# Second filter product of a message-passing layer split into two 64-row halves per chunk

## The edit

A second-filter product becomes two products with 64 contraction rows that accumulate into the same bank: `low` with rows 0-63 (start) and `high` with rows 64-127 (stop). `high` waits on a new semaphore until `low` of the same chunk is done. The order of issue is now low 1, high 0, (small products), high 1, first filter 0, 2, 1, low 2, first filter 3, low 3, high 2, low 0 of the next pair, high 3. The small products use the bank of chunk 2 instead of 3, so `low 2` waits for VectorE to have taken them; it stands ahead of the last first-filter product.

```diff
-        slot_a, slot_b = filt_ps[:, CHUNKS - 1, 0:P], filt_ps[:, CHUNKS - 1, P:2 * P]
+        slot_a, slot_b = filt_ps[:, CHUNKS - 2, 0:P], filt_ps[:, CHUNKS - 2, P:2 * P]
...
-                return nc.tensor.matmul(filt_ps[:, c, :], w2_sb[:, :], h[:, buf, c, :], start=True, stop=True)
+            def low(buf, c):
+
+                return nc.tensor.matmul(filt_ps[:, c, :], w2_sb[0:M, :], h[0:M, buf, c, :],
+                                        start=True, stop=False).then_inc(half_done, 1)
+
+            def high(buf, c, halves):
+
+                pe.wait_ge(half_done, halves)
+                return nc.tensor.matmul(filt_ps[:, c, :], w2_sb[M:P, :], h[M:P, buf, c, :],
+                                        start=False, stop=True).then_inc(filt_ready, 1)
...
+            def begin(g, buf):
 
                 pe.wait_ge(h_done, g + 1)
                 pe.wait_ge(filt_taken, TAKEN_CREDIT - 3 + CHUNKS * g)
...
+                low(buf, 0)
+
+            def third(b, p, g, last):
+
                 pe.wait_ge(filt_taken, TAKEN_CREDIT - 1 + CHUNKS * g)
...
+                low(p % 2, 2)
+
+            def pair(b, odd, p, last):
+
+                g = b * PAIRS + p
+                buf, ahead = p % 2, p + 2
+                more = not last or p + 2 < PAIRS
+                halves = CHUNKS * g
+
+                pe.wait_ge(filt_taken, TAKEN_CREDIT - 2 + CHUNKS * g)
+                low(buf, 1)
+                high(buf, 0, halves + 1)
+                if p in (SLOT_FIRST, SLOT_SECOND):
+
+                    pe.wait_ge(filt_taken, TAKEN_CREDIT - 1 + CHUNKS * g)
+                    slot(b, odd, p, last)
+                high(buf, 1, halves + 2)
+                if more:
+
+                    pe.wait_ge(z_taken, g + 2)
+                    pe.wait_ge(gauss_done, by_two(b, ahead))
+                    filter1(ahead, 0)
+                    filter1(ahead, 2).then_inc(z_ready, 1)
+                    filter1(ahead, 1)
+                third(b, p, g, last)
+                if more:
+                    filter1(ahead, 3).then_inc(z_ready, 1)
+                pe.wait_ge(filt_taken, TAKEN_CREDIT + CHUNKS * g)
+                low(buf, 3)
+                high(buf, 2, halves + 3)
+                if not last or p + 1 < PAIRS:
+                    begin(g + 1, 1 - buf)
+                high(buf, 3, halves + 4)
...
+            begin(0, 0)
```

More of the change, by code:

```diff
@@ L141, in gnn_kernel @@
         h_done = sem("h_done")
+        half_done = sem("half_done")
         filt_ready = sem("filt_ready")
@@ L606, in filter1 @@
                 return nc.tensor.matmul(z_ps[:, c, :], w1_sb[rows, :], gauss[rows, p % 4, t, :], start=True, stop=True)
-            def filter2(buf, c):
-                return nc.tensor.matmul(filt_ps[:, c, :], w2_sb[:, :], h[:, buf, c, :], start=True, stop=True)
+            def low(buf, c):
[5 more added lines that the diff above has]
+                                        start=False, stop=True).then_inc(filt_ready, 1)
             def transpose_x(b, to):
@@ L637, in slot @@
                     output(b + 1)
+            def begin(g, buf):
+                pe.wait_ge(h_done, g + 1)
+                pe.wait_ge(filt_taken, TAKEN_CREDIT - 3 + CHUNKS * g)
+                low(buf, 0)
+            def third(b, p, g, last):
+                pe.wait_ge(filt_taken, TAKEN_CREDIT - 1 + CHUNKS * g)
+                if p == SLOT_FIRST:
+                    pe.wait_ge(slot_done, slots_before(b) + 2 - last)
+                if p == SLOT_SECOND:
+                    pe.wait_ge(slot_done, slots_before(b) + 4 - 2 * last)
+                low(p % 2, 2)
             def pair(b, odd, p, last):
@@ L642, in pair @@
                 more = not last or p + 2 < PAIRS
-                pe.wait_ge(h_done, g + 1)
-                pe.wait_ge(filt_taken, TAKEN_CREDIT - 3 + CHUNKS * g)
-                filter2(buf, 0).then_inc(filt_ready, 1)
+                halves = CHUNKS * g
                 pe.wait_ge(filt_taken, TAKEN_CREDIT - 2 + CHUNKS * g)
-                filter2(buf, 1).then_inc(filt_ready, 1)
+                low(buf, 1)
+                high(buf, 0, halves + 1)
                 if p in (SLOT_FIRST, SLOT_SECOND):
-                    pe.wait_ge(filt_taken, TAKEN_CREDIT + CHUNKS * g)
+                    pe.wait_ge(filt_taken, TAKEN_CREDIT - 1 + CHUNKS * g)
                     slot(b, odd, p, last)
-                pe.wait_ge(filt_taken, TAKEN_CREDIT - 1 + CHUNKS * g)
-                filter2(buf, 2).then_inc(filt_ready, 1)
+                high(buf, 1, halves + 2)
                 if more:
@@ L659, in pair @@
                     filter1(ahead, 0)
+                    filter1(ahead, 2).then_inc(z_ready, 1)
                     filter1(ahead, 1)
-                    filter1(ahead, 2).then_inc(z_ready, 1)
+                third(b, p, g, last)
+                if more:
                     filter1(ahead, 3).then_inc(z_ready, 1)
                 pe.wait_ge(filt_taken, TAKEN_CREDIT + CHUNKS * g)
[L664 to L668, removed]
+                low(buf, 3)
[3 more added lines that the diff above has]
+                high(buf, 3, halves + 4)
             pe.sem_inc(filt_ready, FILT_CREDIT)
```

## What the kernel has to compute

```python
h = jnp.maximum(_layernorm(x, axis=-1), 0.0)
g = jnp.exp(coeff * diff * diff)                       # (i, j, 64), diff = distance - offsets
h_ij = ssp(jnp.einsum('bijg,fg->bijf', g, W1) + b1)    # first filter, K = 64
Wf = jnp.einsum('bijf,gf->bijg', h_ij, W2) + b2        # second filter, K = 128
rf = jnp.einsum('bjd,fd->bjf', r, Wa)
y = jnp.einsum('bjf,bijf->bif', rf, (Wf * A) * A)      # A = distances, r = h
y = ssp(jnp.einsum('bif,df->bid', y, Wd1) + bd1)
y = jnp.einsum('bid,ed->bie', y, Wd2) + bd2
out = x + y
```

## The kernel as it stood

| | before |
|---|---|
| median of three runs | 2970.64 us |
| profiled execution: its time / its span | 2962.24 / 2960.4 us |
| TensorE matmul busy | 2918.1 us, 99% |
| ScalarE busy | 2871.7 us, 97% |
| VectorE busy | 2706.1 us, 91% |
| GpSimd busy | 2529.4 us, 85% |
| DMA, two large queues, share of 16 engines | 61.7% + 36.0% |
| TensorE clock, mean share of full speed granted | 0.996 |

### Its profile

The page is one execution under the profiler, slowest core; times in us unless marked ns, Lnnn a source line. Parts: engine busy times, 40 slices in busy tenths (PEclk is TensorE's granted clock), DMA queues, the critical chain, the costliest instruction groups (busy, mean ns, idle before and its releaser), DMA issues.

```text
span 2960.4 us, 46174 instructions
## 1 busy us (share of the span) xinstructions
PE 2918.1 (99%) x8777; PEld 1151.6 (39%) x8777; DVE 2706.1 (91%) x4624; ACT 2871.7 (97%) x1669; POOL 2529.4 (85%) x1348
## 2 busy tenths in 40 slices
PE   6999999999999999999999999999999999999998
PEld 2333333333333333333333333333333333333333
DVE  4988999999989999999999999999999999999998
ACT  7999999999999999999999999999999999999997
POOL 4878889888789888888888888988888888888886
PEclk9999999999999999999999999999999999999999
DMA  9999999999999999999999999999999999999993
GB/s 256 287 276 267 285 289 287 293 282 276 269 277 308 275 275 295 281 282 284 285 278 276 278 278 290 287 290 286 275 287 276 282 287 282 276 298 280 277 282 123
DMA packets 192675, 822.95 MB, mean 278 GB/s; under 512 B 28688, under 2 KB 61456, under 8 KB 127120
## 3 DMA queue, kind: packets, MB, share of 16 engines
q1 hardware_dynamic: 111376, 556.35, 61.7%
q10 hardware_dynamic: 81280, 266.40, 36.0%
HBM read 814.25 MB, written 8.39 MB: 278 GB/s over the span
## 4 chain that ended last, share of the span: by engine, by line
PE 83%; DMA 9%; POOL 4%; issue 2%; SPq 1%; DVE 1%; POOLq 0%; DVEq 0%; ACT 0%
PE filt_ps L610 53%; PE z_ps L606 28%; DMA sq_wide<-squares 8%; POOL factor L289 3%; SPq L205 1%; DMA squares<-adj_sq 1%; PE filt_ps L621 0%; PE filt_ps L625 0%; PE filt_ps L626 0%; DVE product L384 0%; PE filt_ps L617 0%; PE filt_ps L614 0%; DVE yt L392 0%; DMA adj_sb<-distances 0%; POOL rstd L273 0%
## 5 line engine op out<-in xcount | busy, mean ns | idle before, releaser
L289 POOL TENSOR_TENSOR factor<-sq_wide,rft 128x1024 f32<-128x1024 f32 x1024 | 2409.1, 2361 | 406.7 <-DVE product L384 199.9
L610 PE MATMUL filt_ps<-h,weights_sb 128*128 128x512 f32 x4096 | 1919.8, 606 | 7.6 <-DVE product L384 5.5
L384 DVE SCALAR_TENSOR_TENSOR product<-filt_ps,b_col,factor 128x512 f32<-128x512 f32 x2048 | 1516.7, 743 | 231.6 <-PE filt_ps L610 188.6
L392 DVE TENSOR_REDUCE yt<-product 128x4 f32<-128x512 f32 x2048 | 1382.4, 678 | 3.7 <-issue 3.7
L610 PEld LDWEIGHTS filt_ps<-h,weights_sb 128*128 128x128 f32 x4096 | 725.4, 190 | 1075.0 <-issue 989.0
L524 ACT ACTIVATE soft<-z_ps,weights_sb 128x2048 f32<-128x2048 f32 x512 | 1004.7, 1962 | 54.9 <-PE z_ps L606 53.2
L606 PE MATMUL z_ps<-gauss,weights_sb 64*128 64x512 f32 x4096 | 1021.1, 617 | 11.3 <-ACT soft L524 11.3
L532 ACT ACTIVATE h<-soft 128x2048 f32<-128x2048 f32 x512 | 972.5, 1899 | 0.3
L606 PEld LDWEIGHTS z_ps<-gauss,weights_sb 64*128 64x128 f32 x4096 | 353.5, 186 | 640.9 <-issue 640.5
L513 ACT ACTIVATE sq<-dist_wide,weights_sb 128x2048 f32<-128x2048 f32 x255 | 508.1, 1992 | 9.0 <-DMA dist_wide<-distances 9.0
L518 ACT ACTIVATE gauss<-sq 128x2048 f32<-128x2048 f32 x255 | 485.1, 1902 | 0.0
(11 more groups left out here) (38 smaller groups left out, 258.7 us busy)
## 6 DMA issues: line engine op xcount, KB each, us to landing
sq_wide<-squares SPq DMA_DIRECT2D x512, 1024.0 KB, 14.7
dist_wide<-distances ACTq DMA_DIRECT2D x1016, 256.0 KB, 8.5
squares<-adj_sq SPq DMA_DIRECT2D x512, 8.0 KB
x_sb<-x_t SPq DMA_DIRECT2D x64, 64.0 KB, 7.6
adj_sb<-distances SPq DMA_DIRECT2D x64, 64.0 KB, 15.7
out_t<-out_sb SPq DMA_DIRECT2D x64, 64.0 KB, 15.6
dist_wide<-distances SPq DMA_DIRECT2D x8, 256.0 KB, 5.9
weights_sb<-weights SPq DMA_DIRECT2D x1, 545.5 KB, 6.2
```

Of the source, the lines that this page charges most:

```text
L289: nc.gpsimd.tensor_tensor(factor[:, n % R_RING, :, :].rearrange("p u (c j) -> p u c j", c=GROUPS), sq_wide[:, p % RING, :, n % 2, :].rearr ...
L384: nc.vector.scalar_tensor_tensor(out=product[:, c, :], in0=filt_ps[:, c, :], scalar=b2_col[:, 0:1], in1=factor[:, n % R_RING, c % 2, :], o ...
L392: nc.vector.tensor_reduce(yt[:, odd, first:first + (GROUPS - 1) * ROWS + 1:ROWS], product[:, c, :].rearrange("p (r j) -> p r j", r=GROUPS) ...
L610: return nc.tensor.matmul(filt_ps[:, c, :], w2_sb[:, :], h[:, buf, c, :], start=True, stop=True)
```

## A guess before measuring

TensorE was taken to bound the kernel, with ScalarE close behind. From 2970 us, less 215 for removed changes, plus 130, 54 and some of 38 for waits and returned changes, came about 2943 us, range 2890 to 3020 us.

## On the chip

Slower: a run takes 4.6% more time than it did.

The changed kernel took 3094.66 us, the median of four runs (3092.32 to 3100.76), beside 2964.77 us for the kernel before on the same chip (four runs, 2958.59 to 2971.76). It is slower by 129.9 us. The ratio on record is 1.0457, with a 95% interval of 1.0437 to 1.0476; the two medians give 1.0438.

A forecast was written before the change was run, and what follows sets the result against it.

The forecast's parts named there:

- twelve passes of 0.43 us: TensorE, each pair: twelve pitches of 0.43 us make the pair's work before and after, about 5.14 us.
- two changes between half and full array: TensorE, each pair: changes between 64-row and 128-row products cost roughly 0.2 us each; removing them saves up to 215 us.
- The step that failed: High half waiting for its low half to drain and signal, also delaying the first-filter product behind high 1: 0.25 us per pair, 130 us.
- A second step: Low 2 waiting for VectorE to take the small results: 0.3 us on 128 places, 38 us, part of it hidden.
- The two changes around small products: Small products among 64-row products: each of the 128 places gets two changes back, about 54 us.
- The way named for the slower side: Waits on low halves expose weight load and drain, halves stagger: pair 5.7 us, about 3040 us; slower by over 0.5%: 0.26.
- The floor that ScalarE sets: If the waits are cheaper, ScalarE limits the kernel: span without its 53.2 us of first-filter waiting, about 2907 us.

## Looking back

### Why the prediction was wrong

The main cause: the high half of a chunk waits for its low half, issue is in order, and the next product for the low rows stood behind such a wait. The forecast had this wait at half its size. It cost 0.50 us in each of the 384 pairs without small 128x128 products (there are 512 pairs, eight to a graph), 192 us, and so took back nearly all of the 205 us that the split saved. With that blocked product alone issued one place earlier the kernel took 2998.78 us, 42.8 us over the kernel before instead of 129.9. The rest came in the two pairs of a graph that hold the small products: a low half waited for VectorE to take their results (68 us), and changing between half and full array around them cost 90 us. With VectorE taking these results one chunk earlier as well, the kernel took 2956.51 us, against 2955.97 for the kernel before.

- Right: twelve passes of 0.43 us are a pair's work before and after, and the rest of the 5.55 us is paid at two changes between half and full array. With the blocked product issued earlier, a pair that did not wait for another engine took 5.15 us. So the two changes cost 0.40 us, 205 us over 512 pairs; the forecast had 0.42 and 215 (its own 5.55 less 5.14 gives 0.41). The Trainium skill, page "TensorEngine Tiling (Array Packing)", section "Tiling Modes", says that changing the tiling mode drains TensorE; the trace agrees, with about 0.2 us per change in steady pairs.
- The step that failed: the wait of a high half on its low half was put at 0.25 us per pair, 130 us. It measured 0.50 us in 384 pairs, 192 us. The mechanism was right, the size was not. The tail of the low half's last pass past its pitch is 0.16 us and the signal 0.05, together 0.21, close to the 0.25 put down for a half that has "drained and signalled". What came on top was 0.18 us from the high half's weight load to that of the product behind it, 0.01 to its first pass, and 0.10 us more before its second pass. In the pairs with small products the wait costs nothing: the high half and the product behind it start together (1474.90 and 1474.91).
- The Trainium skill, page "TensorE: Matmul & The Clock Gate", section "The mechanism", says that matmuls keep program order and only weight loads are pulled ahead. Product by product the trace agrees: the blocked product (the first filter's, on the low rows) started at 1510.75, 0.08 us after the high half of chunk 1, which had been waiting and was issued first; issued first itself, it kept its pitch. Its weight load was not pulled ahead of the wait: it came at 1510.74.
- A second step failed by as much: the third chunk's low half waiting for VectorE to take the small results was put at 0.3 us in each of 128 places, 38 us, "part of it hidden", and the sum of 2943 us holds only 4 us of it. With VectorE taking the results before its chunk, pair 2 of a graph lost 0.88 us and pair 5 lost 0.19 us of their length, 68 us, and the kernel gained 59 us on the kernel before. Ahead of the waiting product stood one chunk (0.74 us), one sum (0.68 us), and the three operations that take the results (0.8 us).
- The two changes around small products were put at 54 us, 0.42 us per place as in steady pairs. They measured 0.68 and 0.72 us per place, 90 us, since the high half runs 0.32 us behind the low half when the full array is needed.
- The sum from measured terms is minus 205, plus 192, 90 and 68, which makes plus 145 us; the forecast had minus 27. A graph in mid-run takes 47.63 us against 45.39, which is 143 us over 64 graphs; measured were 129.9. Most of the difference lies outside mid-run: graphs that take longer than these add up to 17 us in the kernel before, most of it among the first graphs, and to 2 us in the changed one.
- The way named for the slower side was halves that run staggered, each wait exposing a weight load and a drain, with a pair of 5.7 us and 3040 us. It came close for the pair (5.65 us), but one wait per pair did it, by what stood behind it. The stagger itself cost nothing in steady pairs: with the blocked product issued earlier the halves ran 0.32 us apart and the pair took 5.15 us. It cost 0.32 us at each group of small products, and those pairs brought the time past 3040. The stated range ended at 3020 us, below this way's own 3040.
- The floor that ScalarE sets was given as 2907 us, the span without its 53.2 us of waiting for the first filter. With both losses gone the kernel stayed at 2956.51 us with ScalarE busy 98.56% in mid-run. Its one wait per graph behind small products stayed too (59.1 us in the whole run), so the floor was not reached, and even the better-ordered split gained nothing here.

### What to carry to other kernels

When two independent streams share one in-order engine, look at what stands behind each wait. A wait that concerns one half of the array stops the other as well, for the producer's tail plus the weight loads that could not run ahead, so issue the other half's next product first. Count a wait only in the places where it occurs, here 384 of 512 pairs, and measure every other place against a pair that is free of it. Before crediting a saving on the busiest engine, look at the second busiest in mid-run. Where an engine waits for a bank that another clears, the other's order of work sets the price; changing the bank only moved the wait.

### What was not expected of the hardware

- The wait of one half on the other, on the same engine, cost 0.50 us on the low rows, though a 64-row pass follows its predecessor every 0.43 us.
- Changing between half and full array cost about 0.20 us per change in steady pairs (0.40 us for two), but 0.68 and 0.72 us for both changes around a group of small products. Of the latter, 0.32 us is the time by which the high half lagged behind the low half.
- The passes of two products on different halves interleave. First-filter product 0 made its first pass at 1510.75, ahead of the second pass of high 1 at 1511.10, although high 1 was issued first.
